# GpSimd normalises the inputs and the cross layer's sums itself, with the orders of four engines rearranged

## The chip, the cores and the metric

The kernel runs on the 8 cores of one Trainium2 chip. Each core computes two images (batch entries) on its own; nothing is exchanged. The metric is the device time of the slowest core, in microseconds.

## What is computed

One decoder layer in fp32 over x [16, 128, 256], with a context of the same shape and a mask of keys:

```python
x = layernorm(x + self_attention(x))     # causal, 16 heads of 16, with a layer norm of its own over x
x = layernorm(x + cross_attention(x))    # rms norm of x, keys from the context, gate sigmoid(x @ wg.T)
x = layernorm(x + experts(x))            # router over 8 experts, top 2, GELU, plus a shared expert
def layernorm(x):
    return (x - mean(x)) / sqrt(var(x) + 1e-5)
```

A layer norm is done here in four steps: sums over the row (`bn_stats`, `bn_aggr`, which give mean and variance in `mv`), the power -0.5 of the variance (`rs`), and (y - mean) * rs over the 128x256 tile.

## The kernel before, in words

A core's two images, b = 0 and 1, are 128 rows by 256 columns each: one tile, tokens on the partitions. Every engine has its own program, an order written out by hand, in which the stages of the two images are interleaved. The engines meet through semaphores: `wait_ge` in a program, `then_inc` on an instruction. Within a program nothing overtakes anything.

The stages of an image, with the names used below:

- `statistics_x` and `norm_x`: sums of the input on VectorE, power on GpSimd (`rstd`), normalised tile `xn` on VectorE. `turn_x` transposes it on TensorE, `normed_a` scales it to `t1`.
- `query_a`, `key_a`, `value_a` are projections on TensorE, `causal_a` writes the causal pattern into PSUM, `maxima_a` are rough score products whose row maxima VectorE takes (`maxima`, `nm`). `turn_maxima` and `scores` put the scores together, ScalarE takes exponentials (`weights`, `e`), `attend_a` multiplies them with the values, `out_a` projects.
- The cross layer: `turn_xr`, `query_b`, `gate_b`, `masked_b`, `maxima_b`, `key_b`, `value_b`, `attend_b`, `out_b`. VectorE's `add_b` adds gate, output and residual to `y_b` and sums it (`mv_b`), GpSimd takes the power `rs_b`, VectorE's `norm_b` writes `x2`. ScalarE copies it into PSUM as a residual (`residual_c`), TensorE transposes it (`turn_x2`).
- The experts: `logits`, `down`, `shared_down`, `spread`, `turn_comb`, `up_shared`, and `up(b, j)` with two matmuls for each j of 0 to 3. `up(0, .)` of the first image lies around `turn_x2` and `logits` of the second.

GpSimd's own program before is short: constants, then the powers, the additions `value_bias` and `residual_a`, `counted_keys`, and for the first layer `norm_a`, which already multiplies a tile on GpSimd with two per-partition scalars. TensorE's program has matmuls whose result nobody reads: `keep_clock` (L715) at the start, `behind_sums(n)` (`keep_busy`, n of them, L723) in two gaps of the cross layer. The weights are loaded by SyncE in 15 transfers without any wait between them.

The transposes are recorded at L704, `up` at L1020, the projections at L692 and L698, the powers `rs_x` and `rs_b` at L219, VectorE's normalisation at L467 (a helper, `normed`, which also serves `xr` and `o_out`).

Of the kernel before, what the change touches and what calls it, by code (L numbers as in the profile page):

```python
# [43 lines left out]
def decoder_layer(nc, x, ctx_in, mask_in, cols_in, rows_in, wa_in, wo_a_in, wb_in, wdn_in,  # L44
                  wup_in, wsu_in, bsd_in, out):
    es = ExitStack()
    with es:
# [164 lines left out]
        @block.gpsimd  # L212
        def _(pool):
            gp = nc.gpsimd

            def rstd(b, mv, rs, ve_ok, rs_ok):

                pool.wait_ge(ve_ok[b], 1)
                gp.tensor_tensor(rs[b][:, :], mv[b][:, 1:2], neg_half[:, 0:1], ALU.pow).then_inc(rs_ok[b], 1)  # L219

            def rstd_a(b):


                pool.wait_ge(ver_ok[b], 1)
                gp.tensor_tensor(rs_r[b][:, :], mv_r[b][:, 1:2], neg_half[:, 0:1], ALU.pow).then_inc(rsr_ok[b], 1)  # L225
                gp.tensor_scalar(var_a[b][:, :], mv_r[b][:, 1:2], EPS_LN - EPS_R, None, ALU.add).then_inc(rsa_ok[b], 1)
                pool.wait_ge(rsr_ok[b], 1)
                gp.tensor_tensor(sd_r[b][:, :], mv_r[b][:, 1:2], rs_r[b][:, :], ALU.mult)
                pool.wait_ge(rsa_ok[b], 1)
                gp.tensor_tensor(rs_a[b][:, :], var_a[b][:, :], neg_half[:, 0:1], ALU.pow).then_inc(rsa_ok[b], 1)  # L230

            def norm_a(b):

                pool.wait_ge(rsa_ok[b], 2)
                pool.wait_ge(xr_ok[b], 1)
                gp.tensor_scalar(x1[b][:, :], xr[b][:, :], sd_r[b][:, 0:1], rs_a[b][:, 0:1], ALU.mult, ALU.mult).then_inc(x1_ok[b], 1)

            def residual_a(b):

                if b == 0:  # L240
                    pool.wait_ge(rows_ld, 16)
                pool.wait_ge(xn_ok[b], 1)
                gp.tensor_tensor(x_bo[b][:, :], x_in[b][:, :], row_bc[:, 0, :], ALU.add).then_inc(xbo_ok[b], 1)

            def counted_keys(b):

                if b == 0:
                    pool.wait_ge(keys_ok, 1)
                pool.wait_ge(den_ok[b], 1)
                gp.tensor_tensor(v_b[b][:, :, DH:], v_a[b][:, :, DH:],  # L250
                                 counted[:, b:b + 1].unsqueeze(1).to_broadcast([P, NH, DH]), ALU.mult).then_inc(den_ok[b], 1)

            def value_bias(b):

                if b == 0:
                    pool.wait_ge(rows_ld, 16)
                pool.wait_ge(vr_sb[b], 1)
                gp.tensor_tensor(v_a[b][:, :, 0:DH], v_a[b][:, :, 0:DH], heads(row_bc[:, 1, :]), ALU.add).then_inc(va_sb[b], 1)  # L258

            gp.memset(identf[:, :], 0.0)  # L260
            gp.memset(identb[:, :], 0.0).then_inc(ident_ok, 1)
            pool.wait_ge(ident_ok, 1)
            for ident in (identf, identb):
                last = gp.affine_select(out=ident[:, :], in_=ident[:, :], compare_op=ALU.not_equal, fill=1.0,
                                        base=0, pattern=[[-1, P]], channel_multiplier=1)
            last.then_inc(ident_ok, 1)
            gp.memset(causal[:, :], 0.0)
            gp.memset(later[:, :], 0.0).then_inc(pattern_ok, 1)
            for b in range(NB):
                gp.memset(v_a[b][:, :, DH:], 1.0).then_inc(den_ok[b], 1)  # L270
            pool.wait_ge(pattern_ok, 1)
            gp.affine_select(out=causal[:, :], in_=causal[:, :], compare_op=ALU.is_ge, fill=BIG,
                             base=0, pattern=[[-1, P]], channel_multiplier=1)
            gp.affine_select(out=later[:, :], in_=later[:, :], compare_op=ALU.is_ge, fill=BIG,
                             base=0, pattern=[[1, P]], channel_multiplier=-1).then_inc(pattern_ok, 1)
            pool.wait_ge(fill_ok, 3)
            rstd(0, mv_x, rs_x, vex_ok, rsx_ok)
            rstd(1, mv_x, rs_x, vex_ok, rsx_ok)
            value_bias(0)
            residual_a(0)  # L280
            residual_a(1)
            counted_keys(0)
            value_bias(1)
            counted_keys(1)
            rstd_a(0)
            norm_a(0)
            rstd_a(1)
            norm_a(1)
            rstd(0, mv_b, rs_b, veb_ok, rsb_ok)
            rstd(1, mv_b, rs_b, veb_ok, rsb_ok)  # L290
            rstd(0, mv_c, rs_c, vec_ok, rsc_ok)
            rstd(1, mv_c, rs_c, vec_ok, rsc_ok)

        @block.scalar
        def _(act):
# [31 lines left out]
            def values_a(b):  # L327

                act.wait_ge(va_mm[b], 1)
                ac.activation(v_a[b][:, :, 0:DH], heads(GA[b][:, 0:D]), ACT.Copy).then_inc(vr_sb[b], 1)  # L330
# [9 lines left out]
            def keys_b(b):  # L340
                act.wait_ge(kb_mm[b], 1)
                ac.activation(flat(k_b[b][:, :, :]), GA[0][:, 0:HALF], ACT.Copy).then_inc(kb_sb[b], 1)
# [70 lines left out]
            keys_a(0)  # L413
            normed_a(1)
            values_a(0)
            keys_b(0)
            turned_maxima(0, 0)
            weights(0, 0, 0)
            weights(0, 0, 1)
            keys_a(1)  # L420
            values_b(0)
            residual_a(0)
            values_a(1)
            turned_maxima(0, 1)
            residual_a(1)
            weights(0, 1, 0)
# [13 lines left out]
            share_of_two(0)  # L440
            inner(0)
            shared_inner(0)
            turned_weights(0)
            residual_c(0)
            residual_c(1)
            turned_x2()
            share_of_two(1)
# [5 lines left out]
        def _(dve):  # L453
# [15 lines left out]
            def statistics_x(b):  # L469
                dve.wait_ge(x_ld[b], 16)  # L470
                statistics(b, 0, x_in[b][:, :])
                gathered(b, 0, mv_x, vex_ok)

            def norm_x(b):
                dve.wait_ge(rsx_ok[b], 1)
                normed(xn[b][:, :], x_in[b][:, :], mv_x[b], rs_x[b]).then_inc(xn_ok[b], 1)

            def normed_a(b):

# [47 lines left out]
            def add_b(b):  # L527
# [9 lines left out]
                dve.drain()  # L537
                statistics(b, 2, y_b[b][:, :])
                gathered(b, 2, mv_b, veb_ok)

            def norm_b(b):
                dve.wait_ge(rsb_ok[b], 1)
                normed(x2[b][:, :], y_b[b][:, :], mv_b[b], rs_b[b]).then_inc(x2_ok[b], 1)

            def turned_x2(b):

# [95 lines left out]
            v.reduce_sum(parity[:, :], identf[:, :].rearrange("p (r a d) -> p a r d", a=2, d=DH), axis=AX.XY).then_inc(head_ok, 1)  # L642
            statistics_x(0)
            norm_weight()
            norm_x(0)
            normed_a(0)
            statistics_x(1)
            norm_x(1)
            queries_a(0)
            normed_a(1)  # L650
            maxima(0, 0)
# [13 lines left out]
            attended(1, 0)  # L665
            maxima(1, 1)
            add_b(0)
            norm_b(0)
            turned_x2(0)
            attended(1, 1)  # L670
            router(0)
            router_weights(0)
            add_b(1)
            weighted(0)
            norm_b(1)
            turned_x2(1)
            router(1)
            router_weights(1)
# [7 lines left out]
        def _(pe):  # L686
# [341 lines left out]
            patterns()  # L1028
            query_a(0)
            key_a(0)  # L1030
            turn_x(1)
            causal_a(0)
            maxima_a(0)
            value_a(0)
            query_a(1)
# [22 lines left out]
            turn_maxima(1, 0)  # L1058
            scores(1, 0)
            turn_xr(1)  # L1060
            query_b(1)
            attend_b(0)
            masked_b(1)
            maxima_b(1)
            behind_sums(3)
            gate_b(1)
            out_b(0)
            turn_maxima(1, 1)
            scores(1, 1)
            behind_sums(4)  # L1070
# [8 lines left out]
            spread(0)  # L1079
            up_shared(0)  # L1080
            up(0, 0)
            up(0, 1)
            turn_x2(1)
            up(0, 2)
            logits(1)
            down(1, range(EC))
# [61 lines left out]
```

## Time and profile before

| | us |
|---|---|
| median of 3 runs | 67.91 (67.75 to 71.83) |
| the profiled execution, its own time | 68.02 |
| span of its slowest core (core 7) | 65.9 |
| spans of the 8 cores | 64.3 to 65.9 |
| busy on core 7: TensorE, VectorE, ScalarE, GpSimd | 54.0, 38.8, 26.0, 13.6 |

The span runs from the first to the last instruction of a core. The profiled execution's own time holds about 2 us more than it: what lies ahead of the first and behind the last instruction. In the rows below PE is TensorE (PEld its loads of weights), DVE is VectorE, ACT ScalarE, POOL GpSimd, SP SyncE. An instruction's row in the timeline has its start, how long it was busy, its engine, line and operation, and in square brackets how long the engine was idle before it and who ended that wait.

### The profile page before, as it was taken

The numbers are of one execution on the slowest core, as the hardware profiler recorded it, in microseconds if no ns is written. First come the engines' busy times: TensorE is split into PE (matmuls) and PEld (weight loads), VectorE is DVE, ScalarE is ACT, GpSimd is POOL, SyncE is SP. The second block draws the span as 40 slices with busy tenths as digits, with TensorE's granted clock in tenths as the row PEclk, the third lists the DMA queues.
The fourth block names the chain that finished last, engine by engine and source line by source line (L and its number), as shares of the span: only waits on it lengthen the run. The fifth ranks groups of instructions, "written<-read, shape, count | busy, mean of one in ns | idle before, by whom it ended". The sixth has DMA issues, their size and how long they took to land.

```text
span 65.9 us, 1679 instructions; the slowest of 8 cores (64.3 to 65.9 us)
## 1 busy us (share of the span) xinstructions
PE 54.0 (82%) x665; PEld 38.5 (58%) x665; DVE 38.8 (59%) x108; ACT 26.0 (39%) x56; POOL 13.6 (21%) x36
## 2 busy tenths in 40 slices
PE   3999989999609994899996998494998999999500
PEld 1326959786208654478875674343894767978200
DVE  4545569993583705686942089954488854725730
ACT  0294452349500565042249702149709521380000
POOL 5930300743000435600083000030000020003030
PEclk9999999999999999999999999999999999999999
DMA  0798999998700000000000000000000000000112
GB/s 0 182 154 263 280 306 339 343 268 288 254 7 10 0 0 5 0 10 0 0 0 0 0 10 0 0 0 0 0 0 0 15 0 0 0 0 0 43 37 80
DMA packets 2551, 4.77 MB, mean 72 GB/s; under 512 B 496, under 2 KB 1136, under 8 KB 2544
## 3 DMA queue, kind: packets, MB, share of 16 engines
q1 hardware_dynamic: 2384, 4.66, 23.4%
q8 instruction: 5, 0.08, 0.5%
q10 hardware_dynamic: 160, 0.01, 0.2%
q14 instruction: 2, 0.02, 0.1%
HBM read 4.41 MB, written 0.26 MB: 71 GB/s over the span
## 4 chain that ended last, share of the span: by engine, by line
PE 57%; DVE 14%; ACT 12%; issue 9%; DVEq 1%; POOLq 1%; POOL 1%; ACTq 0%
ACT e L351 9%; PE GB L863 7%; PE S L715 7%; PE S L843 7%; PE GA L698 6%; PE GA L692 6%; PE GB L692 5%; DVE nm L502 3%; PE GA L972 3%; PE GA L1020 2%; DVE o_q L508 2%; PE S L779 2%; PE S L807 2%; PE GB L993 2%; PE S L993 1%
## 5 line engine op out<-in xcount | busy, mean ns | idle before, releaser
L502 DVE TENSOR_REDUCE nm<-S 128x16 bf16<-128x2048 f32 x4 | 9.1, 2282 | 2.8 <-PE S L779 2.8
L508 DVE STREAM_TRANSPOSE o_q<-GB 128x512 f32<-128x512 f32 x4 | 2.9, 714 | 5.0 <-PE GB L863 5.0
L715 PE MATMUL S<-warm_bf 128*128 128x512 bf16 x10 | 4.4, 626 | 1.0 <-DVE mask_u L627 1.0
L863 PE MATMUL GB<-e,v_a 128*32 128x128 f32 x64 | 2.6, 275 | 3.2 <-issue 2.2
L351 ACT ACTIVATE e<-S,key_bias 128x1024 f32<-128x1024 f32 x4 | 4.2, 1110 | 1.7 <-PE S L852 1.7
L351 ACT ACTIVATE e<-S 128x1024 f32<-128x1024 f32 x4 | 3.9, 1021 | 2.0 <-PE S L852 2.0
L219 POOL TENSOR_TENSOR rs_b<-mv_b,neg_half 128x1 f32<-128x1 f32 x2 | 1.1, 547 | 16.8 <-DVE mv_b L464 16.8
L863 PEld LDWEIGHTS GB<-e,v_a 128*32 128x32 f32 x64 | 1.8, 109 | 4.0 <-issue 2.6
L972 PE MATMUL GA<-t,wdn 128*128 128x128 f32 x32 | 4.1, 280 | 0.0
L972 PEld LDWEIGHTS GA<-t,wdn 128*128 128x128 f32 x32 | 3.7, 192 | 0.0
L258 POOL TENSOR_TENSOR v_a<-v_a,row_bc 128x256 f32<-128x256 f32 x2 | 1.5, 730 | 10.5 <-ACT v_a L330 6.0
L715 PEld LDWEIGHTS S<-warm_bf 128*128 128x128 bf16 x10 | 1.3, 142 | 3.2 <-issue 2.2
L330 ACT ACTIVATE v_a<-GA 128x256 f32<-128x256 f32 x2 | 0.8, 384 | 5.7 <-PE GA L698 5.7
L371 ACT ACTIVATE q_b<-GB,parity 128x256 f32<-128x256 f32 x4 | 1.7, 472 | 3.3 <-PE GB L692 3.3
L692 PE MATMUL GB<-t,wb 128*128 128x128 f32 x16 | 2.3, 286 | 0.8 <-DVE t L497 0.8
L219 POOL TENSOR_TENSOR rs_c<-mv_c,neg_half 128x1 f32<-128x1 f32 x2 | 1.1, 548 | 8.9 <-DVE mv_c L464 8.9
L863 PE MATMUL GB<-e,v_b 128*32 128x128 f32 x64 | 2.2, 276 | 0.7 <-ACT e L351 0.6
L692 PEld LDWEIGHTS GB<-t,wb 128*128 128x128 f32 x16 | 1.9, 191 | 1.3 <-DVE t L497 0.8
L403 ACT ACTIVATE h<-GA,vecs 128x128 f32<-128x128 f32 x8 | 2.3, 364 | 1.0 <-PE GA L972 1.0
L225 POOL TENSOR_TENSOR rs_r<-mv_r,neg_half 128x1 f32<-128x1 f32 x2 | 1.1, 548 | 7.4 <-DVE mv_r L464 7.4
L346 ACT ACTIVATE nmt<-GB 128x128 bf16<-128x128 bf16 x4 | 1.1, 274 | 3.4 <-PE GB L830 3.4
L303 ACT ACT_TABLE_LOAD x1 | 1.3, 1283 | 2.8 <-DVE hs L637 2.8
(165 smaller groups left out, 127.3 us busy)
## 6 DMA issues: line engine op xcount, KB each, us to landing
wb<-in_wb SPq DMA_DIRECT2D x2, 512.0 KB, 8.1
wa<-in_wa SPq DMA_DIRECT2D x3, 256.0 KB, 4.9
wdn<-in_wdn SPq DMA_DIRECT2D x1, 584.0 KB, 10.1
wup<-in_wup SPq DMA_DIRECT2D x1, 512.0 KB, 10.5
x_in<-in_x SPq DMA_DIRECT2D x2, 128.0 KB, 3.1
c_t<-in_ctx SPq DMA_DIRECT2D x1, 256.0 KB, 5.9
row_bc<-in_rows SPq DMA_DIRECT2D x1, 256.0 KB, 7.8
wo_a<-in_wo_a SPq DMA_DIRECT2D x1, 256.0 KB, 8.0
```

Of the source, the lines that this page charges most:

```text
L219: gp.tensor_tensor(rs[b][:, :], mv[b][:, 1:2], neg_half[:, 0:1], ALU.pow).then_inc(rs_ok[b], 1)
L351: ac.activation(e[b][:, 2 * j:2 * j + 2, :, :, :].rearrange("p r c a q -> p (r c a q)"), S[:, 2 * j:2 * j + 2, :, :, :].rearrange("p r c a ...
L403: last = ac.activation(h[b][:, j, :], GA[b][:, j * P:(j + 1) * P], ACT.Gelu, bias=bd_col[:, j:j + 1])
L502: v.tensor_reduce(nm[b][:, :, 0:HP], S[:, :, :, :, :].rearrange("p r c a k -> p r (c a) k"), op=ALU.max, axis=AX.X, negate=True).then_inc( ...
L508: v.transpose(o_q[b][:, :, :].rearrange("p g x -> p (g x)"), GB[b][:, :])
L692: last = mm(dst, w[:, k, m * P:(m + 1) * P], src[:, k, :], start=(k == 0), stop=(k == KC - 1))
L698: last = mm(dst, src[:, k, :], w[:, k, :], start=(k == 0), stop=(k == KC - 1))
L715: mm(bank(r).rearrange("p (n k) -> p n k", k=P), warm_bf[:, :], warm_bf[:, :].unsqueeze(1).to_broadcast([P, 4, P]), start=True, stop=True)
L843: mm(S[:, r, c, :, :], k[b][g, c, :], q[b][g, c, :, :], start=(n == 1 and c == 0), stop=False, skip_group_check=True)
L863: last = mm(o[32 * r:32 * r + 32, c, a], v_[b][:, 2 * (NR * c + r) + a, :], e[b][:, r, c, a, :].rearrange("p (g q) -> p g q", g=NR), start ...
L972: last = mm(GA[b][:, j * P:(j + 1) * P], wdn[:, k, j * P:(j + 1) * P], t3[b][:, k, :], start=(j == 0 and k == 0), stop=(k == KC - 1), skip ...
L993: last = mm(spread_bank(b)[rows, j * P:(j + 1) * P], comb[b][:, n:n + 1].to_broadcast([P, BD]), identf[:, :], start=True, stop=True)
```

## The change

GpSimd gets two functions, `norm_x` and `norm_b`, each with one `tensor_scalar` (subtract the mean, multiply by the power) and a wait on its own power; they stand directly behind the powers. VectorE loses its two. The operands are the same, and so are the semaphores that the consumers wait for. In the same edit some calls are moved in the programs of GpSimd, ScalarE and TensorE.

```diff
--- before.py
+++ after.py
@@ -218,6 +218,16 @@
                 pool.wait_ge(ve_ok[b], 1)
                 gp.tensor_tensor(rs[b][:, :], mv[b][:, 1:2], neg_half[:, 0:1], ALU.pow).then_inc(rs_ok[b], 1)
 
+            def norm_x(b):
+
+                pool.wait_ge(rsx_ok[b], 1)
+                gp.tensor_scalar(xn[b][:, :], x_in[b][:, :], mv_x[b][:, 0:1], rs_x[b][:, 0:1], ALU.subtract, ALU.mult).then_inc(xn_ok[b], 1)
+
+            def norm_b(b):
+
+                pool.wait_ge(rsb_ok[b], 1)
+                gp.tensor_scalar(x2[b][:, :], y_b[b][:, :], mv_b[b][:, 0:1], rs_b[b][:, 0:1], ALU.subtract, ALU.mult).then_inc(x2_ok[b], 1)
+
             def rstd_a(b):
 
 
@@ -275,10 +285,12 @@
                              base=0, pattern=[[1, P]], channel_multiplier=-1).then_inc(pattern_ok, 1)
             pool.wait_ge(fill_ok, 3)
             rstd(0, mv_x, rs_x, vex_ok, rsx_ok)
+            norm_x(0)
             rstd(1, mv_x, rs_x, vex_ok, rsx_ok)
+            norm_x(1)
             value_bias(0)
+            residual_a(1)
             residual_a(0)
-            residual_a(1)
             counted_keys(0)
             value_bias(1)
             counted_keys(1)
@@ -287,7 +299,9 @@
             rstd_a(1)
             norm_a(1)
             rstd(0, mv_b, rs_b, veb_ok, rsb_ok)
+            norm_b(0)
             rstd(1, mv_b, rs_b, veb_ok, rsb_ok)
+            norm_b(1)
             rstd(0, mv_c, rs_c, vec_ok, rsc_ok)
             rstd(1, mv_c, rs_c, vec_ok, rsc_ok)
 
@@ -413,14 +427,14 @@
             keys_a(0)
             normed_a(1)
             values_a(0)
+            turned_maxima(0, 0)
             keys_b(0)
-            turned_maxima(0, 0)
             weights(0, 0, 0)
             weights(0, 0, 1)
             keys_a(1)
             values_b(0)
+            values_a(1)
             residual_a(0)
-            values_a(1)
             turned_maxima(0, 1)
             residual_a(1)
             weights(0, 1, 0)
@@ -440,8 +454,8 @@
             share_of_two(0)
             inner(0)
             shared_inner(0)
+            residual_c(0)
             turned_weights(0)
-            residual_c(0)
             residual_c(1)
             turned_x2()
             share_of_two(1)
@@ -470,10 +484,6 @@
                 dve.wait_ge(x_ld[b], 16)
                 statistics(b, 0, x_in[b][:, :])
                 gathered(b, 0, mv_x, vex_ok)
-
-            def norm_x(b):
-                dve.wait_ge(rsx_ok[b], 1)
-                normed(xn[b][:, :], x_in[b][:, :], mv_x[b], rs_x[b]).then_inc(xn_ok[b], 1)
 
             def normed_a(b):
 
@@ -537,10 +547,6 @@
                 dve.drain()
                 statistics(b, 2, y_b[b][:, :])
                 gathered(b, 2, mv_b, veb_ok)
-
-            def norm_b(b):
-                dve.wait_ge(rsb_ok[b], 1)
-                normed(x2[b][:, :], y_b[b][:, :], mv_b[b], rs_b[b]).then_inc(x2_ok[b], 1)
 
             def turned_x2(b):
 
@@ -642,10 +648,8 @@
             v.reduce_sum(parity[:, :], identf[:, :].rearrange("p (r a d) -> p a r d", a=2, d=DH), axis=AX.XY).then_inc(head_ok, 1)
             statistics_x(0)
             norm_weight()
-            norm_x(0)
             normed_a(0)
             statistics_x(1)
-            norm_x(1)
             queries_a(0)
             normed_a(1)
             maxima(0, 0)
@@ -665,14 +669,12 @@
             attended(1, 0)
             maxima(1, 1)
             add_b(0)
-            norm_b(0)
             turned_x2(0)
             attended(1, 1)
             router(0)
             router_weights(0)
             add_b(1)
             weighted(0)
-            norm_b(1)
             turned_x2(1)
             router(1)
             router_weights(1)
@@ -1028,8 +1030,8 @@
             patterns()
             query_a(0)
             key_a(0)
+            causal_a(0)
             turn_x(1)
-            causal_a(0)
             maxima_a(0)
             value_a(0)
             query_a(1)
@@ -1058,13 +1060,13 @@
             turn_maxima(1, 0)
             scores(1, 0)
             turn_xr(1)
+            behind_sums(3)
             query_b(1)
             attend_b(0)
             masked_b(1)
             maxima_b(1)
-            behind_sums(3)
+            out_b(0)
             gate_b(1)
-            out_b(0)
             turn_maxima(1, 1)
             scores(1, 1)
             behind_sums(4)
@@ -1079,8 +1081,8 @@
             spread(0)
             up_shared(0)
             up(0, 0)
+            turn_x2(1)
             up(0, 1)
-            turn_x2(1)
             up(0, 2)
             logits(1)
             down(1, range(EC))
```

## Rows read from the trace of the kernel before

**Rows 1.** The page: the chain that ended last, its shares by engine.

```profile
PE 57%; DVE 14%; ACT 12%; issue 9%; DVEq 1%; POOLq 1%; POOL 1%; ACTq 0%
```

**Rows 2.** Cores: span from first to last instruction, mean granted clock.

```profile
core 5: 64.7 us, clock 0.995
...
core 7: 65.9 us, clock 1.000
```

**Rows 3.** The chain of core 7: start us, us, what.

```profile
17.62 2.17 issue
19.79 1.07 PE GB L863 x28
```

**Rows 4.** Timeline of core 5, TensorE, first attention of image 0.

```profile
17.49 1.08 PE L863 MATMUL GB<-e,v_a 128*32 128x128 f32 x32
```

**Rows 5.** DMA queues of core 7, 17.0 to 17.5 us: packets, MB, share.

```profile
q8 instruction: 1, 0.02, 12.0%
```

**Rows 6.** DMA queues of core 5, 13.5 to 14.0 us.

```profile
q8 instruction: 1, 0.02, 11.4%
```

**Rows 7.** Timeline of core 7, the start.

```profile
3.84 0.56 POOL L219 TENSOR_TENSOR rs_x<-mv_x,neg_half 128x1 f32<-128x1 f32 x1 [0.70 <-DVE mv_x L464]
...
4.43 0.41 DVE L467 TENSOR_SCALAR xn<-x_in,mv_x,rs_x 128x256 f32<-128x256 f32 x1 [0.71 <-POOL rs_x L219]
...
5.27 0.27 PE L704 MATMUL GA<-identf,xn 128*128 128x128 f32 x1
...
9.13 0.41 PE L779 MATMUL S<-k_a,q_a 32*128 32x128 bf16 x16 [0.23 <-ACT k_a L324]
```

**Rows 8.** Timeline, GpSimd's power and norm_a of image 0.

```profile
26.38 0.57 POOL L230 TENSOR_TENSOR rs_a<-var_a,neg_half 128x1 f32<-128x1 f32 x1
...
27.05 0.56 POOL L236 TENSOR_SCALAR x<-xr,sd_r,rs_a 128x256 f32<-128x256 f32 x1
```

**Rows 9.** Timeline, GpSimd's two-input sum.

```profile
11.87 0.73 POOL L258 TENSOR_TENSOR v_a<-v_a,row_bc 128x256 f32<-128x256 f32 x1 [4.53 <-DMA row_bc<-in_rows]
```

**Rows 10.** Timeline, norm_b of image 0.

```profile
44.33 0.41 DVE L467 TENSOR_SCALAR x<-y_b,mv_b,rs_b 128x256 f32<-128x256 f32 x1 [0.67 <-POOL rs_b L219]
...
44.88 0.30 PE L704 MATMUL GA<-identf,x 128*128 128x128 f32 x1 [0.27 <-DVE x L467]
...
45.86 1.08 PE L863 MATMUL GB<-e,v_b 128*32 128x128 f32 x32 [0.57 <-ACT e L351]
```

**Rows 11.** Timeline, norm_b of image 1.

```profile
52.69 0.55 POOL L219 TENSOR_TENSOR rs_b<-mv_b,neg_half 128x1 f32<-128x1 f32 x1 [8.40 <-DVE mv_b L464]
...
53.27 0.41 DVE L467 TENSOR_SCALAR x<-y_b,mv_b,rs_b 128x256 f32<-128x256 f32 x1
```

**Rows 12.** The chain of core 7 around the second image's transposes.

```profile
53.14 1.10 PE GA L1020 x4
...
54.46 0.43 PE GA L1020 x2
...
54.93 0.58 PE S L698 x4
```

**Rows 13.** Timeline, the cross layer on TensorE.

```profile
34.44 0.44 PE L704 MATMUL GB<-identf,xr 128*128 128x128 f32 x2
...
35.39 1.16 PE L692 MATMUL GB<-t,wb 128*128 128x128 f32 x8 [0.52 <-DVE t L497]
...
38.24 0.82 PE L723 MATMUL GA<-warm_bf 128*128 128x512 bf16 x3
...
40.03 1.10 PE L698 MATMUL GB<-wb,o_t 128*128 128x256 f32 x4
...
42.12 0.23 PE L830 MATMUL GB<-identb,nm 128*128 128x128 bf16 x1 [0.98 <-DVE nm L502]
```

**Rows 14.** Waits: engine line, waited for, us in total, times, longest.

```profile
ACT e L351 <- PE S L852: 3.7, 4, 1.2
```

**Rows 15.** Windows: busy us (instructions) by engine, PEclk, DMA share, GB/s.

```profile
17.60:19.80 2.20, 0.03 (x3) 0.01 (x2) 1.94 (x1) 0.00 (x0) 0.00 (x0) 1.00 0.10 35
```

## The prediction

> **What bounds the kernel now.** I read the page's chain of waits first. Its line by engine gives TensorE 57% of the path, VectorE 14%, ScalarE 12% and GpSimd 1% [rows 1]. Taking work off VectorE therefore pays only where a moved instruction, or one queued behind it, is on the path.
>
> Then the spans of the cores, since the time is that of the slowest: core 7 takes 65.9 us, core 5 64.7 [rows 2]. The chain of core 7 shows a place where they part: after four of the 32 matmuls of the first `attend_a(0)` TensorE stands for 2.17 us, and the releaser is "issue", so no engine is waited for [rows 3]. Core 5 runs all 32 in 1.08 us [rows 4]. The DMA view has the likely cause: one packet of an instruction queue, 0.02 MB, is under way at 17.0 to 17.5 us on core 7 and at 13.5 to 14.0 us on core 5 [rows 5, 6]. I take the stall to be TensorE's next stretch of code, fetched among the weights. SyncE issues those loads whatever the engines do, so I expect the landing to be tied to the DMA traffic, not to how early TensorE arrives. The change permutes TensorE's program ahead of that place and adds nothing to it, so the stall stays at the same matmul and is a floor: ahead of it, on a stalled core, a small delay is absorbed, and a small gain too.
>
> **The four normalisations.** VectorE's takes 0.41 us and starts 0.03 us after the power: 3.84 + 0.56 = 4.40, start 4.43 [rows 7]. No such instruction runs on GpSimd before. Its nearest one, in `norm_a` (128x256 fp32 in SBUF, two per-partition scalars), takes 0.56 us and starts 0.10 us after its own power: 26.38 + 0.57 = 26.95, start 27.05 [rows 8]. So each tile is ready (0.10 - 0.03) + (0.56 - 0.41) = 0.22 us later wherever VectorE was free. That is the price; what is saved is 4 x 0.41 = 1.64 us of VectorE.
>
> The bounds of it: 0 below (a GpSimd as quick as VectorE, against which rows 8 speak), and above the slowest GpSimd row of this size, the two-input sum at 0.73 us [rows 9], which makes 0.07 + 0.32 = 0.39. I take 0.22, because rows 8 differ from it only in one operation.
>
> The Trainium skill (GPSIMD Engine Reference, Engine selection) speaks against the move: for elementwise work on a tile it names VectorE, with GpSimd about 2x slower on two inputs and roughly at line rate on one. The trace shows 0.56 against 0.41, 1.4x, between its two cases; by 2x the instruction would take 0.82 us and each tile be 0.48 late.
>
> `norm_x(0)`: xn is ready at 4.84, and the first transposes start at 5.27, when the ten clock-keeping matmuls are through [rows 7]. At 4.84 + 0.22 = 5.06 plus 0.14 of hand-over (44.74 to 44.88 in rows 10) they could start at 5.20; with the load of the weights in front perhaps 0.1 late. Core 7 has the stall behind this, so I enter 0; with that cover gone it is 0.1, and up to 0.22 on a core where TensorE waits for xn.
>
> `norm_x(1)`: nothing either. `causal_a(0)` is put ahead of `turn_x(1)`, and the products behind both start at 9.13, released by ScalarE's k_a [rows 7]; on both sides of the change the query's work on VectorE is over before. The 0.22 us by which xn of the second image is late lie beside `causal_a(0)`, which runs in its place.
>
> `norm_b(0)`: x2 comes at 44.74 + 0.22 = 44.96. The transposes start 0.14 later, at 45.10, and take about 0.4. The next on TensorE, `attend_b(1)`, starts at 45.86 behind e [rows 10]. Zero, with 0.36 us of cover; at the upper bound the cover would be 0.2 and still hold.
>
> `norm_b(1)` is on the path. The power ends at 52.69 + 0.55 = 53.24, VectorE starts at 53.27 and x2 is ready at 53.68, so VectorE was not late either [rows 11]. Now it is ready at 53.34 + 0.56 = 53.90. On TensorE before: `up(0,0)` and `up(0,1)` from 53.14 to 54.24, the transposes to 54.46, `up(0,2)` of 0.43 us to 54.89, `logits(1)` at 54.93: no gap over 0.04 us [rows 12]. The change puts `turn_x2(1)` behind `up(0,0)` alone. That ends at 53.14 + 1.10/2 = 53.69; the transposes can start at 53.90 + 0.14 = 54.04. TensorE stands 0.35 us in a stretch that had no gap, and `up(0,1)` and `up(0,2)` follow. `logits(1)` starts at 54.89 + 0.35 = 55.24 instead of 54.93, and `down(1)`, `spread(1)` and the last `up(1, .)` hang on it. Entry +0.31. Bounds: with x2 no later than now, transposes at 53.82, it is 54.89 + 0.13 - 54.93 = 0.09; with x2 0.39 us late it is 0.48.
>
> **The moved instructions.** `behind_sums(3)` goes ahead of `query_b(1)`, into TensorE's wait for t2: the transposes of xr start at 34.44, the query at 35.39 [rows 13]. Its three matmuls last 0.82 us [rows 13], the last one's pipeline included; they can start between 34.66 (two transposes issue in 0.22, as in rows 12) and 34.88. The query is then 0.1 to 0.2 late. It is wanted only when e releases the attention, which it nearly hides behind: +0.05 (0 to 0.2). `out_b(0)` goes ahead of `gate_b(1)`: it starts at 40.03, and with two such groups of 1.10 us TensorE is through at 42.23 at the latest, where the maxima's turn starts at 42.12 [rows 13]: 0 to 0.1, and I take 0, since a second group's matmuls begin while the first one's end is still in the pipeline. The swaps on ScalarE move copies ahead of exponentials for which it stood 3.7 us in all behind TensorE's products, 1.2 at most [rows 14]; their cover is these waits: zero, and a copy's 0.3 us where one is gone. GpSimd's two residual sums change places well ahead of their use: zero. No DMA moves and none is passed. What is queued behind GpSimd's new waits on its own power is the other image's power, which waits for later sums anyway.
>
> **Sum**, against the profiled execution: 0 + 0 + 0 + 0.31 + 0.05 + 0 = +0.36 us on its own time of 68.02, so 68.4. That execution lies 0.1 above the median of the runs, 67.91; on the median the sum is 68.3 us. With all lower bounds it is 68.0, with all upper ones (0.48 + 0.2 + 0.1 + 0.22) 68.9.
>
> **The rivals.**
> 1. *It costs nothing* (67.9): GpSimd hands over as fast as VectorE, or a later wait takes the 0.35 us in. For it: GpSimd's spans are rough in a profile. Against it: its two starts in rows 8 are 0.67 us apart. Chance 0.21.
> 2. *Faster, by the code fetch*: TensorE asks for its code at another moment, and on every core the packet gets in among the weights as early as on core 5. The spans would be 64.7 instead of 65.9: -1.2 + 0.36, so 67.1 us. It decides from a packet before 14 us on all cores; one core alone is worth little, as the next slowest follows closely. Against it: nothing that sets its queue is changed. Chance 0.12.
> 3. *GpSimd at half of VectorE's speed*: each tile 0.48 us late, 0.57 at `norm_b(1)`, 0.1 at `norm_b(0)`, 0.05: 68.6. Chance 0.1. The skill's 2x, above, would give this.
> 4. *The stall grows* on some core by as much as the two cores differ, 1.2 us, because the fetch lands later still: 69.5. Chance 0.05.
> 5. *The clock falls*: TensorE now stands from about 38.3 to 40.0, where `behind_sums(3)` and the gate were. At 1.2 instead of 2.4 GHz, `out_b(0)` and gate would take twice their 2.2 us: 70.5. Against it: in 2.20 us with TensorE busy 0.03 the granted clock stayed at 1.00 [rows 15]. Chance 0.02.
>
> **The numbers.** The forecast has 0.5, and the time is its own, 68.3. The range 67.1 to 68.9 holds it with its bounds and rivals 1 and 3, and ends at rival 2; half of 2, 4 and 5 are left out, 0.13. Two per cent, 1.36 us, is about what a measurement of this kernel tells from no change. Faster by that (under 66.55) is what rival 2 has beyond its own price, 0.05; slower (over 69.27) is rival 5 and part of 4, 0.05; within it 0.90.
>
> **What would show it.** GpSimd's x2 row of 0.56 us, starting 0.10 after its power. TensorE's L704 of the second image behind two matmuls of L1020 and idle 0.3 us before it, released by GpSimd. `logits(1)` 2.1 us after the start of `up(0,0)` instead of 1.8. VectorE 1.6 us less busy, and its waits as much longer. On the slowest core the 28 remaining matmuls of `attend_a(0)` at about 19.8, as now. I am wrong if those start earlier on all cores, if they come another microsecond late, or if the granted clock falls behind 38 us.

## The result, and the profile after

The change makes the kernel slower: 69.63 to 69.82 us against 67.75 to 67.91 for the kernel before beside it, a ratio of 1.028 (95% interval 1.024 to 1.033). That is 1.9 us more, where 0.4 were forecast; the predicted 68.3 us and the whole range up to 68.9 lie below it.

The spans of the cores come first. In this execution cores 6 and 7 ran at a lower granted clock than the others, which also happens to the kernel before, so only cores 0 to 5 are read below.

```profile
core 0: 66.0 us, clock 0.985
core 1: 67.8 us, clock 1.000
core 2: 66.6 us, clock 0.992
core 3: 67.9 us, clock 1.000
core 4: 66.3 us, clock 0.985
core 5: 67.6 us, clock 1.000
```

There are two groups: 66.0 to 66.6 us, and 67.6 to 67.9 us. Before, the six lay at 64.3 to 65.5, and core 7 at 65.9 [rows 2]. So there are two questions: what costs every core a microsecond or so, and what costs cores 1, 3 and 5 another.

**The start.** The timeline of core 3, kernel after; what answers to [rows 7]:

```profile
4.52 0.56 POOL L219 TENSOR_TENSOR rs_x<-mv_x,neg_half 128x1 f32<-128x1 f32 x1 [1.39 <-DVE mv_x L478]
5.18 1.23 POOL L224 TENSOR_SCALAR xn<-x_in,mv_x,rs_x 128x256 f32<-128x256 f32 x1
...
6.56 0.45 PE L706 MATMUL GA<-identf,xn 128*128 128x128 f32 x1 [1.07 <-POOL xn L224]
...
8.12 2.08 PE L694 MATMUL GB<-t,wa 128*128 128x128 f32 x8
...
9.99 1.25 PE L694 MATMUL GA<-t,wa 128*128 128x128 f32 x8
```

GpSimd starts 0.10 us after its own power (4.52 + 0.56 = 5.08, start 5.18), as in [rows 8]. But the instruction lasts 1.23 us, not 0.56. Each tile is 0.07 + 1.23 - 0.41 = 0.89 us late, four times the 0.22 of the forecast. TensorE stands 1.07 us for xn, released by GpSimd. Then the query projection, eight matmuls, takes 2.08 us. In [rows 13] the same form takes 1.16, and so does this very projection on core 3 before the change. Core 0 of the kernel after shows the other group, on its timeline:

```profile
4.54 1.23 POOL L224 TENSOR_SCALAR xn<-x_in,mv_x,rs_x 128x256 f32<-128x256 f32 x1
5.88 0.14 PEld L706 LDWEIGHTS GA<-identf,xn 128*128 128x128 f32 x1 [1.29 <-issue]
5.91 0.30 PE L706 MATMUL GA<-identf,xn 128*128 128x128 f32 x1 [0.42 <-POOL xn L224]
...
6.93 1.16 PE L694 MATMUL GB<-t,wa 128*128 128x128 f32 x8
```

The same 1.23 us on GpSimd, a gap of 0.42, and a query of 1.16. Cores 1 and 5 look as core 3 (2.08), cores 2 and 4 as core 0: the slow query makes the group. It is not alone: from the first transposes to the first products core 3 takes 12.04 - 6.56 = 5.48 us, and 9.85 - 5.68 = 4.17 before. Of these 1.31 us more the query has 0.92; the rest lies in the causal pattern's matmuls ahead of it and the key's behind it.

What core 3 and core 2 did ahead of their gaps differs too; core 3, then core 2 of the kernel after:

```profile
1.04 4.45 PE L717 MATMUL S<-warm_bf 128*128 128x512 bf16 x10 [1.04 <-DVE mask_u L633]
...
1.04 3.83 PE L717 MATMUL S<-warm_bf 128*128 128x512 bf16 x10 [1.04 <-DVE mask_u L633]
```

Three such matmuls take 0.82 us in [rows 13], ten of them 4.45 here. So core 3 had run at the slower rate from its start and had not risen when it came to stand; core 2 rose ahead of the end of its ten, then stood 1.32 us, longer than core 3, and ran its query in 1.16.

**The cross layer's sums.** Core 2 of the kernel after, timeline; what answers to [rows 10] and then to [rows 11, 12]:

```profile
43.41 0.55 POOL L219 TENSOR_TENSOR rs_b<-mv_b,neg_half 128x1 f32<-128x1 f32 x1 [8.40 <-DVE mv_b L478]
44.06 1.24 POOL L229 TENSOR_SCALAR x<-y_b,mv_b,rs_b 128x256 f32<-128x256 f32 x1
...
45.45 0.30 PE L706 MATMUL GA<-identf,x 128*128 128x128 f32 x1 [1.17 <-POOL x L229]
...
45.79 1.08 PE L865 MATMUL GB<-e,v_b 128*32 128x128 f32 x32
...
52.62 0.57 POOL L219 TENSOR_TENSOR rs_b<-mv_b,neg_half 128x1 f32<-128x1 f32 x1 [7.32 <-DVE mv_b L478]
...
53.06 0.67 PE L1022 MATMUL GA<-wup,hc 128*128 128x256 f32 x2
53.29 1.24 POOL L229 TENSOR_SCALAR x<-y_b,mv_b,rs_b 128x256 f32<-128x256 f32 x1
...
54.58 0.33 PE L706 MATMUL GA<-identf,x 128*128 128x128 f32 x1 [0.85 <-POOL x L229]
...
54.75 0.27 PE L706 MATMUL GB<-identf,x 128*128 128x128 f32 x1
...
54.86 1.03 PE L1022 MATMUL GA<-wup,hc 128*128 128x256 f32 x4
...
55.72 0.51 PE L700 MATMUL S<-wdn,t 128*128 128x8 f32 x4
```

In [rows 10] `attend_b(1)` started 0.98 us after the transposes, when e came. Now it starts 0.34 after them, right behind: the cover is used up. Around `norm_b(1)` TensorE stands 0.85 us, and `logits(1)` starts 55.72 - 53.06 = 2.66 us after `up(0,0)`; before it was 54.93 - 53.14 = 1.79 [rows 12].

**Where the 2.7 us of core 3 are.** Start times on TensorE, and one end on VectorE, from the timelines of the two kernels. Core 3 has a stall of 0.80 us in `attend_a(0)` before and none after; core 2 has 1.10 us before and 0.91 after.

| us | core 3 before | after | late by | core 2 before | after | late by |
|---|---|---|---|---|---|---|
| first transposes | 5.68 | 6.56 | 0.88 | 5.31 | 6.20 | 0.89 |
| first products | 9.85 | 12.04 | 2.19 | 9.43 | 10.13 | 0.70 |
| `attend_a(0)` | 17.83 | 20.02 | 2.19 | 17.50 | 18.11 | 0.61 |
| `turn_maxima(1,1)` | 41.37 | 43.06 | 1.69 | 41.34 | 41.78 | 0.44 |
| `attend_b(1)` | 45.11 | 47.05 | 1.94 | 45.09 | 45.79 | 0.70 |
| `logits(1)` | 54.17 | 56.99 | 2.82 | 54.16 | 55.72 | 1.56 |
| end of VectorE's last instruction | 63.03 | 65.76 | 2.73 | 63.00 | 64.50 | 1.50 |

Three steps carry it: the start (0.6 on core 2, 2.2 on core 3, of which a shorter stall, or none, takes back 0.2 and 0.5), `norm_b(0)` with 0.25, and `norm_b(1)` with 0.87. On core 3 VectorE has 1.54 us less work than before (36.72 against 38.26), as forecast, and that buys nothing.

### The profile page after: what moved, and what is told of

Read it like the earlier page. It is cut to its first block, busy times and chain, and to the rows that moved or that the text cites. A ratio compares the mean times of both kernels' runs of the same rounds, so it can differ in the third digit from the quotient of the medians.

```text
span 70.6 us, 1679 instructions; the slowest of 8 cores (66.0 to 70.6 us)
## 1 busy us (share of the span) xinstructions
PE 60.0 (85%) x665; PEld 43.1 (61%) x665; DVE 36.9 (52%) x104; ACT 25.9 (37%) x56; POOL 18.6 (26%) x40
## 4 chain that ended last, share of the span: by engine, by line
PE 59%; DVE 11%; POOL 8%; issue 7%; ACT 4%; DMA 3%; DVEq 2%; POOLq 1%; ACTq 0%
PE GA L700 8%; PE GB L865 8%; PE GA L974 6%; PE S L845 5%; PE GA L694 5%; PE GB L694 5%; POOL xn L224 4%; DMA x_in<-in_x 3%; ACT e L365 3%; PE GA L1022 3%; DVE nm L512 2%; PE GB L706 2%; PE GB L982 2%; PE GB L995 2%; POOL x L229 2%
## 5 line engine op out<-in xcount | busy, mean ns | idle before, releaser
L974 PE MATMUL GA<-t,wdn 128*128 128x128 f32 x32 | 4.8, 313 | 0.0
L717 PE MATMUL S<-warm_bf 128*128 128x512 bf16 x10 | 3.7, 548 | 1.0 <-DVE mask_u L633 1.0
L974 PEld LDWEIGHTS GA<-t,wdn 128*128 128x128 f32 x32 | 4.5, 223 | 0.0
L700 PE MATMUL GB<-wb,o_t 128*128 128x256 f32 x8 | 2.5, 448 | 1.6 <-DVE o_t L524 1.6
L700 PEld LDWEIGHTS GB<-wb,o_t 128*128 128x128 f32 x8 | 1.6, 221 | 2.0 <-issue 1.8
L1022 PE MATMUL GA<-wup,hc 128*128 128x256 f32 x8 | 2.7, 448 | 0.0
L845 PE MATMUL S<-q_b,k_b 32*128 32x256 f32 x32 | 2.7, 460 | 0.0
```

The source lines that it names most:

```text
L700: last = mm(dst, src[:, k, :], w[:, k, :], start=(k == 0), stop=(k == KC - 1))
L717: mm(bank(r).rearrange("p (n k) -> p n k", k=P), warm_bf[:, :], warm_bf[:, :].unsqueeze(1).to_broadcast([P, 4, P]), start=True, stop=True)
L845: mm(S[:, r, c, :, :], k[b][g, c, :], q[b][g, c, :, :], start=(n == 1 and c == 0), stop=False, skip_group_check=True)
L974: last = mm(GA[b][:, j * P:(j + 1) * P], wdn[:, k, j * P:(j + 1) * P], t3[b][:, k, :], start=(j == 0 and k == 0), stop=(k == KC - 1), skip ...
L1022: last = mm(up_bank(b), hc[b][:, j, :], wup[:, j, :], start=False, stop=(j == EC - 1), skip_group_check=True)
```

## The experiments

Theory A: GpSimd's `tensor_scalar` with a subtraction costs 1.23 us wherever it stands, and everything follows from that. Rival B: the two operations cost alike, and something around the four places (DMA traffic, a shared access to memory with VectorE) made them slow. Beside it stood the question whether the orders of the four engines cost or give anything.

### The price by itself

Seven `tensor_scalar` on 128x256 fp32, into a tile of their own, in GpSimd's idle time in the kernel before:

```diff
+            for dst, a, b, op0, op1 in (
+                    (0, 0, 0, ALU.subtract, ALU.mult), (1, 0, 0, ALU.mult, ALU.subtract),
+                    (2, 0, 0, ALU.add, ALU.mult), (3, 0, 0, ALU.mult, ALU.add),
+                    (4, 0, 0, ALU.mult, ALU.mult), (5, 0, 0, ALU.subtract, None), (6, 0, 0, ALU.mult, None)):
```

> The kernel before, with seven extra GpSimd tensor_scalar instructions of 128x256 fp32 into a scratch tile, placed behind the second image's norm_a, where GpSimd has nothing to do until about 43.7 us. In order: subtract-multiply, multiply-subtract, add-multiply, multiply-add, multiply-multiply, subtract alone, multiply alone. Theory A (the price lies in the operation): subtract-multiply takes 1.23 us here too, away from every pressure of its place in the changed kernel, and multiply-multiply 0.56. Theory B (the place makes it slow: an operand just written by GpSimd's own power, or VectorE's traffic beside it): subtract-multiply takes 0.56 here. Within A, if subtraction is the slow one, multiply-add and add-multiply stay at 0.56; if two different operations in one instruction are slow, all four mixed ones take 1.23 and both single ones 0.56 or less. The time itself stays that of the kernel before, 67.8, as the sum of the seven (at most 7 us) ends ahead of the next power.

The timeline of GpSimd in that kernel:

```profile
34.80 0.55 POOL L237 TENSOR_SCALAR x<-xr,sd_r,rs_a 128x256 f32<-128x256 f32 x1
35.34 1.24 POOL L297 TENSOR_SCALAR trial<-xr,sd_r,rs_a 128x256 f32<-128x256 f32 x1
...
36.56 1.24 POOL L297 TENSOR_SCALAR trial<-xr,sd_r,rs_a 128x256 f32<-128x256 f32 x1
...
38.86 0.56 POOL L297 TENSOR_SCALAR trial<-xr,sd_r,rs_a 128x256 f32<-128x256 f32 x1
39.39 1.09 POOL L295 TENSOR_SCALAR trial<-xr,sd_r 128x256 f32<-128x256 f32 x1
```

In the order of the loop: subtract and multiply 1.24, multiply and subtract 1.24, add and multiply 0.56, multiply and add 0.56, multiply twice 0.56, subtract alone 1.09, multiply alone 0.92. The distances between starts say the same as the durations: 36.56 - 35.34 = 1.22, and 39.39 - 38.86 = 0.53. The price hangs on the operation, not on the place; rival B falls. The kernel itself took 68.28 us in its one execution, against 67.83 to 68.65 for the kernel before beside it.

### The change with the forecast's price

In both new functions (here `norm_b`) the mean is multiplied instead of subtracted, so this kernel leaves the layer norm's subtraction out:

```diff
-                gp.tensor_scalar(x2[b][:, :], y_b[b][:, :], mv_b[b][:, 0:1], rs_b[b][:, 0:1], ALU.subtract, ALU.mult).then_inc(x2_ok[b], 1)
+                gp.tensor_scalar(x2[b][:, :], y_b[b][:, :], mv_b[b][:, 0:1], rs_b[b][:, 0:1], ALU.mult, ALU.mult).then_inc(x2_ok[b], 1)
```

> The changed kernel with multiply in place of subtract in the four normalisations on GpSimd, so that each is two products; the mean is multiplied instead of subtracted, so what it computes is not a layer norm. Everything else is the changed kernel. Theory A: the instruction takes 0.56 instead of 1.23 us, TensorE's first transposes start within 0.25 us of the kernel before, and the time is what was forecast for the change, 68.1 to 68.5. Theory B (the orders of the engines, not the price of the instruction, cost the time): it stays at 69.7.

Ratio 0.998 (0.992 to 1.003). Core 2 of this kernel, timeline:

```profile
52.21 0.67 PE L1022 MATMUL GA<-wup,hc 128*128 128x256 f32 x2
52.42 0.55 POOL L229 TENSOR_SCALAR x<-y_b,mv_b,rs_b 128x256 f32<-128x256 f32 x1
...
53.03 0.33 PE L706 MATMUL GA<-identf,x 128*128 128x128 f32 x1
...
54.17 0.51 PE L700 MATMUL S<-wdn,t 128*128 128x8 f32 x4
```

With 0.55 us the whole loss is gone, 0.998 instead of 1.028. The steps of the forecast can now be read at their own price. `turn_x2(0)` comes 0.21 us later behind `turn_maxima(1,1)` than before on each core (2.97 against 2.76; forecast 0.22), and `attend_b(1)` not at all (3.74 against 3.75): the cover of 0.36 held. `up(0,0)` to `logits(1)` takes 54.17 - 52.21 = 1.96, so 0.16 more than before, where +0.31 was entered. The transposes follow x2 by 0.06 us there (52.42 + 0.55 = 52.97, start 53.03), not by the 0.14 of the forecast.

### The orders without the move, and the move without the orders

The first is the kernel before with after's orders in GpSimd, ScalarE and TensorE; the second has all four normalisations on GpSimd and before's orders. Two of the first kernel's moves:

```diff
+            causal_a(0)
             turn_x(1)
-            causal_a(0)
...
             up(0, 0)
+            turn_x2(1)
             up(0, 1)
-            turn_x2(1)
```

> The changed kernel with all four normalisations back on VectorE, at their old places, so that only the moved calls on GpSimd, ScalarE and TensorE are left. Theory A: x2 of the second image is back at 0.44 us behind the up matmuls' start, the transposes behind up(0,0) cost about 0.1 us and behind_sums about 0.05: 67.8 to 68.1, the same as before. Theory B: the orders carry most of the loss, 69 or more.

> The kernel before with only the four normalisations moved to GpSimd and every order of the other engines as before. Theory A: all of the loss is here. The second image's transposes come behind up(0,1) at 54.24 but x2 is ready only at about 54.6, so TensorE stands about 0.5 us there instead of 1.0, and the start is as late as in the changed kernel, or later, because the second image's transposes now stand ahead of causal_a: 69.3 to 70.0. Theory B (the orders): 68.0.

Orders alone: 0.991 (0.983 to 0.998), 67.31 to 67.71 us and so below the 67.8 to 68.1 expected. Move alone: 1.024 (1.017 to 1.032). The move is the loss. Two pairs of orders deserve a look, because their worth depends on how late the tile is:

- `turn_x2(1)` ahead of `up(0,1)`. `up(0,0)` to `logits(1)` is 1.75 us with an early x2 (1.80 in the old order), but 2.66 with a late one (2.43 in the old order, where `up(0,1)` runs meanwhile). It gives 0.05 or costs 0.23.
- `causal_a(0)` ahead of `turn_x(1)`. From query to first products: 3.27 us with the late xn in the old order (core 0 of the move alone), 2.91 in the new one (core 0 of the kernel after). With an early xn the shortest is 2.86 in both orders (core 7 of the kernel before: 6.27 to the 9.13 of [rows 7]; core 3 of the orders alone). So of the second image's 0.89 the old order lets 0.41 through and the new one 0.05.

The stall of [rows 3] was there in the move alone, on seven of eight cores, with 0.80 to 1.62 us; the lateness at the start did not shorten it to nothing.

### Each pair of normalisations by itself

The kernel before with `norm_x` alone on GpSimd, then with `norm_b` alone.

```diff
             rstd(0, mv_x, rs_x, vex_ok, rsx_ok)
+            norm_x(0)
...
             rstd(0, mv_b, rs_b, veb_ok, rsb_ok)
+            norm_b(0)
```

> The kernel before with only the two normalisations of the inputs on GpSimd, with subtraction. The norms alone, all four, gave 69.5 in the fast runs. By the chain's arithmetic the cross layer's pair costs 0.33 us at the first image (transposes to 46.2 where the attention could start at 45.86) and 0.43 at the second (x2 at 54.57, transposes at 54.71, logits 0.43 late), 0.76 in all; the inputs' pair has what is left of 1.7, some 0.9, which is the lateness of one tile (0.07 + 0.82). Theory A: 68.6 to 68.9. Rival (the code fetch behind the start absorbs it, as the prediction had it): 67.8 to 68.0.

> The kernel before with only the two normalisations of the cross layer's sums on GpSimd, with subtraction. Theory A: 0.76 us over before, worked out from the chain: 0.33 at the first image, 0.43 at the second; 68.4 to 68.8. Rival (only the second image's is on the path, the first one's cover holds, as the prediction had it): 0.43, 68.2 or less.

`norm_x` alone: 1.017 (1.012 to 1.022), so 1.1 us where the forecast had 0. Cores 1 and 7 run their query in 2.08 us, the others in 1.16. Two timelines of this kernel; core 7 at the start:

```profile
4.96 1.24 POOL L224 TENSOR_SCALAR xn<-x_in,mv_x,rs_x 128x256 f32<-128x256 f32 x1
...
6.34 0.45 PE L705 MATMUL GA<-identf,xn 128*128 128x128 f32 x1 [0.85 <-POOL xn L224]
...
7.91 2.08 PE L693 MATMUL GB<-t,wa 128*128 128x128 f32 x8
```

and core 3 in `attend_a(0)`:

```profile
18.14 0.41 PE L864 MATMUL GB<-e,v_a 128*32 128x128 f32 x4
20.44 1.07 PE L864 MATMUL GB<-e,v_a 128*32 128x128 f32 x28 [1.90 <-issue]
```

That core had stood 0.80 us before. Its first four matmuls come 0.31 later here (18.14 against 17.83), and the stall is longer, not shorter: it does not end at a fixed time and so does not swallow what comes late ahead of it. The packet of the instruction queue moved as well. On cores 0, 3 and 5 it lies at 17.5 to 18.0, 18.0 to 18.5 and 17.0 to 17.5 us, against 13.0 to 13.5, 16.5 to 17.0 and 13.5 to 14.0 before, though neither TensorE's program nor the loads were changed. That is one execution each; what moved it is open.

`norm_b` alone gave no ratio: there is one comparable time, 68.87 us, against 67.5 to 67.8 before. On its cores 0 to 6 `turn_maxima(1,1)` to `attend_b(1)` takes 4.00 instead of 3.75, as in the change, and `up(0,0)` to `logits(1)` 2.43 instead of 1.80, as in the move alone, together 0.88 where 0.76 was expected. For the time of the kernel it is inconclusive, for the two places not.

### Filling the gap at the start

The change, with three more clock-keeping matmuls ahead of the first transposes:

```diff
-            keep_clock(3, 10)
+            keep_clock(3, 13)
```

> The changed kernel with 13 instead of 10 clock-keeping matmuls at the start, so that TensorE is busy until GpSimd's xn is there. In the changed kernel cores 1, 3 and 5 stand 0.8 to 1.1 us in front of the first transposes and run the eight query matmuls behind them in 2.08 us instead of 1.16; their spans are 67.6 to 67.9 against 66.0 to 66.6 of cores 0, 2 and 4. Theory A (the gap in TensorE's work in front of the transposes is why those matmuls run at half rate): query at 1.16 on every core, no span over 67, 68.6 to 69.0 instead of 69.7. Rival (those cores are slow only because their x lands late): their query stays at 2.08 and the time at 69.7.

1.015 (1.010 to 1.021); 68.52 to 68.97 us. Core 3, timeline:

```profile
5.20 1.23 POOL L224 TENSOR_SCALAR xn<-x_in,mv_x,rs_x 128x256 f32<-128x256 f32 x1
...
6.57 0.30 PE L706 MATMUL GA<-identf,xn 128*128 128x128 f32 x1
...
7.60 1.16 PE L694 MATMUL GB<-t,wa 128*128 128x128 f32 x8
```

The transposes start at the same 6.57, but the query takes 1.16 on all eight cores, and the spans are one group again, 65.8 to 66.6 us. The ratio falls from 1.028 to 1.015, which is 0.9 us. On core 3 the first products come 1.54 us earlier than in the change (10.50 against 12.04), and 0.51 of that goes into a stall that is back. On core 3 of the change the granted clock reads 1.00 from 5.5 to 12 us, so the granted clock alone does not show this loss; the durations do.

How long TensorE stands does not by itself say which core is hit. Cores 1, 3 and 5 of the change stood 0.92, 1.07 and 0.81 us and were slow; core 2 stood 1.32 and was not. The move alone had gaps up to 1.59 and no slow query. What the five slow cores (these three, and 1 and 7 of `norm_x` alone) share is both things: their ten clock-keeping matmuls took 4.45 us, so they had not risen yet, and then they stood 0.81 us or more. Cores with 4.45 and a gap of up to 0.57 were not slow, nor were those that had risen ahead of their gap. One core breaks the pattern: core 0 of `norm_x` alone had 4.45, stood 1.06 and ran its query in 1.16. So the slow query reads as a rise that the gap put off, not as a fall. The Trainium skill (TensorE: Matmul & The Clock Gate, What's actually happening) says that the array's clock is gated by its recent activity and has the two levels 1.2 and 2.4 GHz. That fits a projection that takes 2.08 us in one place and 1.16 in another; that the gate did it was not shown apart from these durations and from the added matmuls.

### A layer norm without a subtraction

VectorE writes the negated mean into a column of its own, and GpSimd adds it (the layer norm is then computed as before; here `norm_b`):

```diff
+                v.tensor_scalar(minus_b[b][:, :], mv_b[b][:, 0:1], -1.0, None, ALU.mult).then_inc(veb_ok[b], 1)
...
-                gp.tensor_scalar(x2[b][:, :], y_b[b][:, :], mv_b[b][:, 0:1], rs_b[b][:, 0:1], ALU.subtract, ALU.mult).then_inc(x2_ok[b], 1)
+                gp.tensor_scalar(x2[b][:, :], y_b[b][:, :], minus_b[b][:, 0:1], rs_b[b][:, 0:1], ALU.add, ALU.mult).then_inc(x2_ok[b], 1)
```

> The changed kernel with the same normalisation written as an addition: VectorE writes the negated mean (128x1, some 0.12 us) behind each image's sums while GpSimd takes the power, and GpSimd adds it and multiplies. The result is the same layer norm. The price run had 1.24 us for any form with a subtraction and 0.56 for any mix of additions and products, so theory A: GpSimd's instruction takes 0.56 us, the negation hides under the power of 0.56 us, and the time is that of the two-product form, 67.5 to 68.1, the same as before. Rival: GpSimd's normalisation with fresh operands is slow whatever the operation, 69.7. The transposes of x2 in the second image start about 0.9 us behind the first up matmul and TensorE stands 0.3 us ahead of them.

1.009 (1.006 to 1.012). It takes back two thirds of the loss, but not all, and less than expected. GpSimd's part is as expected: 0.55 us. Two things were not. It starts 0.18 after its power (not 0.10), having one more semaphore to wait for; and the chain of core 5 has a pause on VectorE in the statistics of the first layer, a place that the edit doesn't touch:

```profile
23.54 0.43 DVE parts L476
24.00 0.48 issue
24.48 0.21 DVE mv_r L481
```

Such a pause of 0.47 to 0.50 us stands there on every core. In the kernel with two multiplications, which lacks the additional instructions in VectorE's program, the same two rows of core 5 are 0.04 us apart. From `logits(0)` to `up(0,0)` there are 0.24 us more as well (6.50 against 6.26). What makes the 0.48 is open.

### The stall in the first attention

The prediction took it for TensorE's code, fetched among the weights. If so, fewer weights in the way would bring the code early. In the kernel before, and in the kernel with the new orders and VectorE's normalisations, SyncE waits ahead of the load of `wdn` until TensorE's first scores are through:

```diff
+            sp.wait_ge(s_mm[0], 1)
             load(wdn[:, :, :], wdn_in, wdn_ld)
```

> The kernel before with one line added: SyncE waits for the first image's scores (about 14 us) before it issues the last four weight loads, the experts' (1.2 MB, first used at 46 us). Theory A (TensorE's stall of up to 2.2 us inside the first attention is a code fetch that queues behind the weights): with these loads out of its way the instruction packet comes before 16 us on every core, the 32 matmuls run through on every core, the maxima's turn of the second image starts at about 20.3 everywhere, and the slowest span falls to about 65: 66.9 to 67.3. Rival (the fetch is late because TensorE asks late, whatever the queue holds): the stalls stay on four to six cores and the time at 67.7.

> The same line in the kernel with the moved orders and VectorE's normalisations. The orders alone gave 67.5 with one stalled core of eight in the profiled run, against five in the kernel before. Theory A (their gain over before is only fewer stalls, by the luck of the fetch): both kernels come out within 0.2 us of each other, 66.9 to 67.3. Rival (the orders gain on their own): this one is 0.4 us faster than the other.

Kernel before with late weights: 0.991 (0.986 to 0.996), 67.12 to 67.93 us where 66.9 to 67.3 was expected. New orders with late weights: 0.988 (0.982 to 0.995), with 67.01 us as its lowest. The packet of the instruction queue now lies between 13.0 and 14.5 us on all eight cores, and no core stalls. Core 7, which stood 2.17 us in [rows 3], in the timeline of the kernel before with late weights:

```profile
17.57 0.97 PEld L864 LDWEIGHTS GB<-e,v_a 128*32 128x32 f32 x32
17.60 1.21 PE L864 MATMUL GB<-e,v_a 128*32 128x128 f32 x32
```

In the change itself core 2 shows the same link from the other side. Its DMA queues at 17.0 to 17.5 us:

```profile
q1 hardware_dynamic: 68, 0.08, 44.9%
q8 instruction: 1, 0.02, 11.6%
```

TensorE stands 0.91 us in `attend_a(0)` and goes on at 19.44, about two microseconds behind that packet, as core 7 did before (19.79 behind 17.0 to 17.5, [rows 3, 5]). In the kernel before the stall goes with the packet core by core: cores 0 and 5 have it at 13.0 to 14.0 us and run through, cores 1 to 4 and 7 at 16.5 to 17.5 and stand 0.80 to 2.17; core 6, at 16.0 to 16.5, takes 1.38 us for its 32 matmuls instead of 1.08. Delay the bulk loads, and both the late packet and the stall go; so the queue of weights is shown to be behind both. That the packet holds TensorE's code is inferred from the kind of its queue and from "issue" as the releaser. The last of the kernels is the best one of the study, 1.2% under the kernel before; its lead over late weights alone lies inside the two intervals.

## Why the prediction was wrong, point by point

- **The price of the moved instruction: wrong, and this is the step that failed.** "I take 0.22, because rows 8 differ from it only in one operation." That one operation is what the price hangs on: 1.23 us against 0.56. The upper bound, the two-input sum's 0.73 [rows 9], was no bound either. With 0.89 us per tile for 0.22 the rest of the working gives most of the loss.
- **`norm_b(1)` at +0.31: right mechanism, mis-sized by the price.** The place, the gap behind `up(0,0)` and the wait on GpSimd are as forecast. The formula, 0.31 + (0.89 - 0.22) = 0.98, measured 0.87. At the forecast's own price it measured 0.16. My reading of "no gap over 0.04 us" in [rows 12] was too strict: the 1.10 us of four matmuls hold the last one's way through the array, so the row looks fuller than TensorE is. And `logits(1)` waits for copies of the transposes too, which leaves some 0.2 us of play. The hand-over of 0.14 was also 0.08 too long.
- **`norm_b(0)` at 0 with 0.36 of cover: right as far as its price went.** At 0.56 us nothing moved. At 1.24 us the cover broke, and 0.25 us came through.
- **`norm_x(0)` at 0: wrong twice.** "0.22 on a core where TensorE waits for xn" became 0.89, and the second image's part lay beside `causal_a(0)` as forecast. But on some cores the gap kept TensorE at its slower rate, which cost 1.31 us up to the first products, 0.92 of it in the query: a cost that the sum did not have at all. And the stall did not absorb the rest as a floor would: with `norm_x` alone a core still stood 1.90 us, later than before. It went only where TensorE arrived more than two microseconds behind the packet (core 3 of the change: packet at 16.5 to 17.0, arrival at 20.02), and then gave back 0.5.
- **The moved instructions at +0.05: no loss, as good as forecast or better.** Alone they gave 0.991 (0.983 to 0.998); in that execution only one core stalled, for 0.36 us, so part of the gain may be the stall's. With the stall gone on both sides (0.991 and 0.988, overlapping) the orders' own gain is too small to be told. `turn_maxima(1,0)` to `turn_maxima(1,1)`, the stretch of `behind_sums(3)` and `out_b(0)`, is 9.18 us on core 2 on both sides.
- **Rival 5, the clock falling in the cross layer: right to hold it small.** TensorE stood 1.73 us ahead of `out_b(0)` and its rows there stayed at 1.10. The clock did cost something, but at the start, where no case of mine looked.
- **Rival 3, GpSimd at half speed: the right direction, too small.** The Trainium skill's rule for it (GPSIMD Engine Reference, Engine selection), about 2x VectorE's time on two inputs, would have been 0.82 us. The trace shows 3.0x VectorE's 0.41 for this instruction (1.23) and 1.4x for the one with add or multiply: neither of its two cases. The rival's 68.6 also holds 0.1 too much: at 0.48 us late, so 0.26 beyond the forecast's 0.22, `norm_b(0)` would still have 0.36 - 0.26 = 0.10 of its cover left and cost nothing.
- **The stall as a code fetch among the weights: the link to the weights right, the independence wrong.** Late weights remove the late packet and the stall. But the prediction also took the landing as untouched by how early TensorE arrives, and with only `norm_x` moved the packets came up to 4.5 us later (core 0) in the one execution read.

The account for the change's slowest core, against the one of before: 67.9 - 65.9 = 2.0 us of span, from a late start of 0.9 and a slow stretch of 1.3, less 0.5 for the stall that went, plus 0.25 and 0.87, less 0.1 at the end (2.7 on core 3), and core 3 had been 0.7 below the slowest.

## What to carry to other kernels

Take the price of an instruction on GpSimd from a row with the same operations: a subtraction in `tensor_scalar` costs 1.23 us on 128x256 fp32, an addition or a multiplication 0.56, so (x - m) * r stays on VectorE at 0.41, or becomes (x + (-m)) * r, which here was still 0.9% slower than the kernel before. Where one price carries four terms of a sum and no row shows it, the range must be as wide as a price twice or three times off makes it, covers and following waits included. When TensorE's program is long and weights stream in for the first 17 us, look for the instruction queue's packets: holding the last weights back a little was worth 0.9% here, with one line.

## What the runs showed of the hardware

- GpSimd's `tensor_scalar` on 128x256 fp32 SBUF to SBUF with per-partition scalars: 0.56 us for two operations out of add and multiply, 1.24 with a subtraction in either place, 1.09 for a subtraction alone, and 0.92 for one multiplication alone, which is more than for two.
- GpSimd starts 0.10 us after its own power, 0.18 with a second semaphore in front, against 0.03 for VectorE after GpSimd [rows 7].
- Eight fp32 matmuls took 2.08 us instead of 1.16 on five cores in two kernels, with a granted clock of 1.00 on cores 1, 3 and 5 of the change. All five had run ten clock-keeping matmuls in 4.45 us and then stood 0.81 to 1.07; cores whose ten took less, 3.83 for one, stood up to 1.59 without loss. Three added matmuls in the gap removed it on all eight.
- An instruction queue carries packets of 0.02 MB. Behind the weights one lay at 17.0 to 17.5 us on a core that stood for 2.17 us [rows 3, 5], with the last loads held back at 13.0 to 14.5 us on all.
- Two small instructions and two drains for each image in VectorE's program came with a pause of 0.48 us in a stretch that they don't belong to. It was not taken further.
